# First attention: the reciprocal inside the next unit's scores, the null score as a maximum, mixed values copied in twos

### Which function is being tuned?

```python
xn = layernorm(x, g_in)
q = (xn @ Wq).reshape(b, n, H, DH).transpose(0, 2, 1, 3) * scale
k, v = split(xn @ Wkv)                      # one key and value head for all 16
k = concat([null_key, k]); v = concat([null_value, v])
sim = einsum('bhid,bjd->bhij', q, k) + concat([null_attn_bias, attn_bias])
sim = where(causal_mask | padding, -max, sim)
attn = softmax(sim)
out = einsum('bhij,bjd->bhid', attn, v)     # then @ Wo, layernorm
...
# the rest: _L0_ffn_ref quantises its weights (qgroup), rotary attention, experts
```

### What does the change do?

The reciprocal of the unit before is called between the second and the third score block of a unit, and no longer behind all four. The null score is written by a reduction with a maximum over one element in place of a copy. Units 0 and 1 (and 2 and 3) of a pair write their mixed values into four different column blocks of one PSUM bank, and one copy of 128x512 takes both; units 2 and 3 of the last pair are still copied alone. The weight steps start one unit later.

```diff
+        def alone(hp, u):
+            return hp == PAIRS_A - 1 and u >= 2
+        def mixes_copied(hp, u):
+            return hp * 2 + (u - 1 if alone(hp, u) else u // 2)
...
             def mix_copy(hp, u):
                 i, bh, W = unit(u)
+                if not bh and not alone(hp, u):
+                    return
                 act.wait_ge(s_pv, hp * 4 + u + 1)
-                dst = oT[:, hp, :].rearrange("p (b i c) -> p b i c", b=B, i=2)[:, 2 * bh:2 * bh + 2, i, :]
-                act.activation(dst, ps[:, 6, 0:2 * P].rearrange("p (b c) -> p b c", b=2), ACT.Identity,
+                n = 1 if alone(hp, u) else 2
+                first = 2 * bh if alone(hp, u) else 0
+                dst = oT[:, hp, :].rearrange("p (b i c) -> p b i c", b=B, i=2)[:, first:first + 2 * n, i, :]
+                act.activation(dst, ps[:, 6, first * P:(first + 2 * n) * P].rearrange("p (b c) -> p b c", c=P), ACT.Identity,
                                bias=vn_c[:, 0:1]).then_inc(s_oev, 1)
...
-                dve.tensor_copy(px[u][:, :, W].rearrange("p (h b) -> p b h", b=2), null_scores(hp, i, bh))
+                dve.tensor_reduce(px[u][:, :, W].rearrange("p (h b) -> p b h", b=2), null_scores(hp, i, bh).unsqueeze(3), AX.X, ALU.max)
                 k = u % 2
                 for hd in range(2):
+                    if hd:
+                        after(invert, hp, u, 1)
                     for b2 in range(2):
...
-                    weight_step(hp * 8 + 2 * u)
+                    weight_step(hp * 8 + 2 * u - 2)
                     add(hp, u)
-                    after(invert, hp, u, 1)
                     rowmax(hp, u)
                     if u == 0 and hp == 0:
                         values()
-                    weight_step(hp * 8 + 2 * u + 1)
+                    weight_step(hp * 8 + 2 * u - 1)
...
-                if not (hp * 4 + u == 0):
-                    pe.wait_ge(s_oev, hp * 4 + u)
+                if mixes_copied(hp, u) and (not bh or alone(hp, u)):
+                    pe.wait_ge(s_oev, mixes_copied(hp, u))
                 for b2 in range(2):
                     for jt in range(i + 1):
                         for hd in range(2):
-                            ins = pe.matmul(ps[hd * DH:(hd + 1) * DH, 6, b2 * P:(b2 + 1) * P], v_sb[:, t, :],
+                            at = 2 * bh + b2
+                            ins = pe.matmul(ps[hd * DH:(hd + 1) * DH, 6, at * P:(at + 1) * P], v_sb[:, t, :],
```

More of the change, by code:

```diff
@@ L877, in weight_step @@
                 kind, i = count // W_STEPS, count % W_STEPS
-                if kind > 2:
+                if not 0 <= kind <= 2:
                     return
@@ L1356, in early_output @@
                     if hp == pairs[0]:
-                        pe.wait_ge(s_oev, pairs[-1] * 4 + (3 if pairs[-1] == PAIRS_A - 1 else 4))
+                        pe.wait_ge(s_oev, pairs[-1] * 2 + 2)
                     ins = pe.matmul(ps[:, 7, t * P:(t + 1) * P], oT[:, hp, t * P:(t + 1) * P], wo_sb[:, hp, :],
@@ L1405, in _ @@
             ins.then_inc(ev("wkv_turned"), 1)
-            pe.wait_ge(s_oev, PAIRS_A * 4)
+            pe.wait_ge(s_oev, PAIRS_A * 2 + 1)
             for h in range(HB):
```

### Where does the old version spend its time?

One profiled execution on the slowest core, in us unless ns is written; L12 is line 12 of the kernel. 1 busy time (PEld: TensorE's weight loads), 2 busy tenths in 40 slices (PEclk: granted clock), 3 DMA queues, 4 the chain that ended last, 5 costly groups with the idle time before them and its releaser, 6 DMA issues.

```text
span 436.4 us, 7607 instructions
## 1 busy us (share of the span) xinstructions
PE 363.3 (83%) x2626; PEld 289.9 (66%) x2626; DVE 327.5 (75%) x827; ACT 235.6 (54%) x737; POOL 170.9 (39%) x137
## 2 busy tenths in 40 slices
PE   1977888878998896375969859988988999999996
PEld 1654655645667784154858748877777878888885
DVE  4588799868775357799697877368959989986564
ACT  1266677759886335543664705475536524536431
POOL 4145455555444142546685568242350040130000
PEclk9989899989999998888898969999989999999999
DMA  5710111001100020000000001304102100000001
GB/s 153 233 33 22 34 31 44 21 26 42 33 25 2 2 84 0 2 2 0 0 0 2 2 0 43 86 2 123 47 0 86 43 2 0 2 2 3 0 10 39
DMA packets 20869, 13.93 MB, mean 32 GB/s; under 512 B 2392, under 2 KB 19936, under 8 KB 20832
## 3 DMA queue, kind: packets, MB, share of 16 engines
q1 hardware_dynamic: 16016, 10.25, 8.0%
q10 hardware_dynamic: 4816, 3.21, 2.5%
HBM read 12.92 MB, written 0.52 MB: 31 GB/s over the span
## 4 chain that ended last, share of the span: by engine, by line
PE 55%; DVE 26%; issue 6%; ACT 6%; POOL 5%; DMA 1%; DVEq 0%; ACTq 0%; POOLq 0%
PE ps L1308 4%; PE ps L1325 4%; PE ps L1630 4%; DVE px L826 4%; PE ps L1622 4%; PE ps L1502 4%; PE ps L1468 3%; POOL px L377 3%; PE ps L1508 3%; PE ps L1597 3%; PE ps L1601 3%; PE ps L1272 2%; PE ps L1598 2%; PE ps L1602 2%; PE ps L1290 2%
## 5 line engine op out<-in xcount | busy, mean ns | idle before, releaser
L377 POOL TENSOR_TENSOR px<-px,rec 128x1024 f32<-128x1024 f32 (+1 forms) x32 | 52.0, 1626 | 66.6 <-DVE rec L839 66.6
L719 ACT ACTIVATE oT<-ps,weight_stat 128x512 f32<-128x512 f32 x56 | 38.3, 686 | 50.8 <-PE ps L1598 50.6
L492 ACT ACTIVATE px<-px,negm 128x129 f32<-128x129 f32 (+1 forms) x128 | 56.6, 449 | 14.0 <-DVE negm L834 13.7
L1196 DVE SCALAR_TENSOR_TENSOR oT<-ps,weight_stat,oT 128x512 f32<-128x512 f32 x56 | 41.7, 748 | 22.1 <-ACT oT L719 18.4
L408 POOL TENSOR_TENSOR px<-px,rec 128x1024 f32<-128x1024 f32 (+1 forms) x16 | 30.4, 1902 | 36.6 <-DVE rec L1027 36.6
L1325 PE MATMUL ps<-pt,v_sb 128*64 128x128 f32 x384 | 29.9, 293 | 15.4 <-DVE pt L847 9.5
L1325 PEld LDWEIGHTS ps<-pt,v_sb 128*64 128x64 f32 x384 | 22.3, 144 | 27.3 <-DVE pt L847 17.5
L826 DVE CUSTOM_DVE_ANT_0 px<-ps,bias 128x128 f32<-128x128 f32 (+1 forms) x128 | 37.8, 349 | 0.0
L847 DVE COPY pt<-ps 128x512 f32<-128x512 f32 x32 | 22.0, 689 | 18.4 <-PE ps L1308 17.8
L1308 PE MATMUL ps<-identf,px 128*128 128x128 f32 x192 | 28.5, 286 | 4.9 <-POOL px L377 4.9
L1308 PEld LDWEIGHTS ps<-identf,px 128*128 128x128 f32 x192 | 21.8, 144 | 13.8 <-issue 9.8
(11 more groups left out here) (237 smaller groups left out, 968.3 us busy)
## 6 DMA issues: line engine op xcount, KB each, us to landing
wraw<-in_L_ffn_w SPq DMA_DIRECT2D x12, 192.0 KB, 2.6
bias<-in_fside_16xSxS ACTq DMA_DIRECT2D x7, 256.0 KB, 2.6
bias<-in_fside_16xSxS ACTq DMA_DIRECT2D x7, 128.0 KB, 2.1
k_rot<-in_L_ffn_w SPq DMA_DIRECT2D x2, 448.0 KB, 3.3
kv_sb<-in_L_ffn_w SPq DMA_DIRECT2D x2, 448.0 KB, 3.4
kv_sb<-in_L_ffn_w SPq DMA_DIRECT2D x4, 192.0 KB, 2.6
x_sb<-in_x SPq DMA_DIRECT2D x2, 256.0 KB, 2.8
wq_full<-in_L_cond_Wq SPq DMA_DIRECT2D x1, 512.0 KB, 4.6
```

The lines of the kernel that those rows point to most:

```text
L377: pool.tensor_tensor(px[u][:, :, 0:W], px[u][:, :, 0:W], rec[u][:].unsqueeze(2).to_broadcast([P, 4, W]), ALU.mult).then_inc(s_norm, 1)
L492: ins = act.activation(px[u][:, k, 0:W + 1], px[u][:, k, 0:W + 1], ACT.Exp, bias=negm[u][:, k:k + 1], scale=-1.0, accum_out=sums[u][:, k:k ...
L719: act.activation(gate[n % NBUF], ps[:, 2 * (n % 2), :], ACT.Silu, scale=st[n // (2 * FG) % 2][:, 2, s:s + 1]).then_inc(ev("gate_ready"), 1)
L1196: dve.scalar_tensor_tensor(out=up[n % NBUF], in0=ps[:, 2 * (n % 2) + 1, :], scalar=st[n // (2 * FG) % 2][:, 2, FG + s:FG + s + 1], in1=gat ...
```

### How long did it take before?

| | |
|---|---|
| median of three runs | 439.0 us |
| the profiled execution, its time and span | 438.11 us, 436.4 us |
| TensorE matmul busy over the span | 363.3 us (83%) |
| VectorE busy | 327.5 us (75%) |
| ScalarE busy | 235.6 us (54%) |
| GpSimd busy | 170.9 us (39%) |
| TensorE busy from 22 to 150 us (first attention) | 107.3 of 128 us |
| VectorE, ScalarE, GpSimd busy in the same stretch | 98.3, 90.5, 62.8 us |

### Faster or slower?

The kernel now needs 4.5% more time.

The changed kernel took 459.9 us (median of four runs, 455.2 to 464.0) where the kernel before took 438.2 (four runs by now): a ratio of 1.0453, 95% interval 1.0414 to 1.0492. It is some 21 us slower; 434.0 had been forecast.

The account below looks back on a forecast made before the run. The bound was the first attention's chain of waits through VectorE, GpSimd and TensorE. Savings of 8 us less 1 back gave 7, of which 5 was counted on: 434.0 us, range 430.5 to 437.5.

Parts of the forecast that it names:

- "6 x 0.68, 4 us" from the earlier reciprocal: First attention: reciprocal ahead of GpSimd's product no longer waits for two score blocks, 0.34 us each, about six times; saves 4 us.
- "3 us" from the null score as a maximum: First attention: maximum form does not wait for GpSimd, saving about 0.4 us on each of some eight long copies; 3 us.
- "1 us" from the weight steps: First attention: first unit's weight steps move one unit later, taking 1.14 us off the chain of waits; 1 us saved.
- "1 us back" from the copies in twos: First attention: copying mixed values in twos lengthens the copy on the chain by 0.13 us per pair; 1 us lost.
- The way to the other side that was named: First attention: late exponentials stall VectorE 0.4 us in most of 32 units, larger copies hold mixing; gain lost, 442.0 us.

### Why was the prediction wrong?

**The main cause.** The reciprocal between the second and third score block releases GpSimd's product while VectorE still has to take the running minimum of the unit. That minimum has two SBUF inputs, and in this kernel such an instruction does not get through while GpSimd's product runs. It waited until the product's end in 31 of 32 units: 31.8 us in all against 5.0 before, for 128x4 elements. The minimum releases the exponentials, they the next reciprocal, so the wait repeats in a loop. Moving the reciprocal alone, in the kernel before, made it 4.7% slower; putting it back, in the changed kernel, gave 438.0 us against 441.5 for the kernel before on the same chip.

**How the loss divides.** As ratios to the kernel before: the change with the reciprocal back at the end 0.9912; with the reciprocal in the middle but the minimum as a one-input reduction 1.0081; the change itself 1.0453. So 1.0453 - 1.0081, 3.7% or 16 us, went with the form of the minimum, two SBUF inputs in place of a reduction. Some 6 us more stood between the reciprocal in the middle (1.0081) and at the end (0.9938), both with the minimum as a reduction; in the middle the weight steps, next in line, waited for the same product (a 128x8 step took 1.12 us on the mean). With these steps turned into reductions as well, middle and end took 436.1 and 435.6 us.

**"6 x 0.68, 4 us" from the earlier reciprocal: the step that failed.** It took the two blocks of 0.34 us off the path from scores to GpSimd's product and looked only at who waits for the reciprocal. What the earlier product would hold up was not asked; that the weight steps wait for GpSimd was said, but not that the move would make them wait more. The rows were there: the null copy, 173 ns on the median and 1658 at most, was read as long only while GpSimd's product ran. The same reading belonged to every VectorE instruction that the move would bring under the product, and the first of them was the minimum. It looked harmless at 130 to 164 ns only because it was issued 0.14 us ahead of the product. Even with those waits gone (minimum, null score and weight steps as reductions) the 4 us were not there: 436.1 us with the reciprocal in the middle against 435.6 at the end. In that pair of runs the exponentials ended the wait before the reciprocal, and VectorE idled there for 19.7 us in the middle against 12.5 at the end, so the earlier place was partly spent on waiting.

**"3 us" from the null score as a maximum, "1 us" from the weight steps, "1 us back" from the copies in twos: about right together, not told apart.** The reduction was never held up (103 to 163 ns; 17.5 us of copies became 4.8). The kernel with all of the change but the reciprocal's place was 0.9% faster, 3.5 us by the medians of 438.0 and 441.5, where these terms sum to 3. Inside the sum two readings were off. The chain of the kernel before holds six long null copies (0.56 to 0.58 us) and not eight, and each of them ended with GpSimd's bias update, not with its product: the copy at 115.95 us ended at 116.53, an update (line 372) that ran from 115.83 to 116.50. None of the longer copies under a product stood on the chain. And the larger mix copy took 0.69 us against 0.47 on the median, 0.22 more, where 0.13 had been estimated without a row. In the changed kernel the null score's term was void: with the reciprocal alone moved, the plain copy too took 5.0 us, because the minimum ahead of it had already sat out the product.

**The way to the other side that was named: a fact, but not the cause.** It said that the exponentials would not be done in the middle of a unit and that VectorE would stand there, for 442 us. VectorE did stand: 17.0 us idle before the reciprocal against 5.3. But with the minimum, the null score and the weight steps as reductions VectorE stood 19.7 us there in the middle and 12.5 at the end, and the two took 436.1 and 435.6 us: standing there costs nothing that the runs resolve.

**The wait itself.** The minimum issued at 116.11 us ended at 117.40, with a product that ran from 115.49 to 117.38; issued 0.14 us ahead of the product it took 0.16; and as a reduction, issued at 116.02 under a product from 115.40 to 117.30, it took 0.16. The Trainium skill, page "SBUF — State Buffer", section "Who interferes with whom", says that a VectorE instruction with two SBUF inputs contends with a GpSimd instruction that reads SBUF, that whoever issues second is held until the other is done, and that a reduction does not contend on this chip. The trace agrees on all three. Two inputs are not the whole of it: the null copy, with one SBUF input, was held too (1.37 us), and so was a weight step with one (128x8 elements, 0.16 us with the reciprocal at the end, up to 1.50 in the middle).

**What stays open.** How much of the 3.5 us came from each of the null score, the copies in twos and the shifted weight steps was not run. How much of the 21 us passed through a lower TensorE clock was not run either, but two pairs of heads had a granted clock of 1.00 in both kernels. They took 14.60 and 13.87 us before and 16.78 and 15.88 after (lines in the last section). That is 2.0 to 2.2 us more for each, so an estimate of 16 to 17 us for eight pairs stands without any lower clock; the other 4 or 5 are not divided.

### What carries over to other kernels?

Before moving an instruction that releases another engine, list what the old order let slip in ahead of that engine, and ask of each whether it can run beside it: a short duration in the trace may only mean that it was issued 0.14 us early. A wait for GpSimd does not go away when one instruction is made immune; it passes to the next one in line that can be held, from the null copy to the minimum, and from the minimum to the weight steps. Here its cost was gone when the minimum, the null score and the weight steps were all reductions (0.985 of the kernel before, wherever the reciprocal stood), and smaller when the product started behind the minimum (0.991).

### What did the runs show of the hardware?

VectorE's wait for GpSimd shows in the profile as a longer instruction and not as idle time: its busy time rose by 10.8 us with the same number of instructions. The wait can be worked out: the minimum's four lengths in a pair of heads, 0.44, 1.29, 1.56 and 0.71 us, are what is left of a product of 1.04 or 1.89 us when two long or two short blocks have passed since its start. The hold runs the other way too. In the kernel before, this weight step was issued just ahead of a product, and that product, begun at 42.27 us, took 2.92 us instead of 1.89:

```profile
42.21 1.22 DVE L917 SCALAR_TENSOR_TENSOR wint<-wraw,q_stat 128x1024 bf16<-128x1024 f32 x1
```

TensorE, which waited more, was also granted less clock in a stretch. These are the windows of the kernel before and of the changed one (start and end, length, busy time and count of TensorE, its weight loads, VectorE, ScalarE and GpSimd, then the granted clock, DMA share, GB/s):

```profile
45.00:69.00 24.00, 21.79 (x196) 15.68 (x198) 20.97 (x95) 17.36 (x63) 11.86 (x10) 0.93 0.09 26
69.00:91.00 22.00, 16.70 (x155) 10.93 (x152) 19.84 (x75) 15.69 (x57) 13.37 (x9) 0.99 0.13 38
```

```profile
45.00:69.00 24.00, 17.39 (x159) 12.51 (x160) 20.91 (x80) 15.80 (x57) 9.03 (x7) 0.93 0.10 31
69.00:91.00 22.00, 17.82 (x124) 12.22 (x125) 17.25 (x62) 11.36 (x39) 9.84 (x8) 0.77 0.07 23
```

The granted clock of 0.77 is a mean: from 82 to 90 us it was 0.50, the level of 1.2 GHz, and from 69 to 81 it was 0.98. It fell while TensorE stood idle, for 2.72 us until 81.31. In the changed kernel's chain of waits two query products then took 2.01 us at 88.14 us, and 1.05 at 107.63.

The two pairs of heads at a granted clock of 1.00, each from the start of its first product to that of the next pair, the kernel before first:

```profile
57.95:72.55 14.60, 11.80 (x115) 8.07 (x114) 14.51 (x58) 11.05 (x40) 8.11 (x6) 1.00 0.12 33
104.20:118.07 13.87, 12.30 (x117) 8.46 (x116) 10.92 (x50) 12.01 (x44) 7.13 (x7) 1.00 0.11 34
```

```profile
60.83:77.61 16.78, 12.61 (x121) 8.60 (x120) 14.91 (x57) 10.89 (x38) 8.16 (x6) 1.00 0.09 29
115.49:131.37 15.88, 12.31 (x120) 8.42 (x116) 11.89 (x49) 11.91 (x43) 7.14 (x6) 1.00 0.11 30
```
